# Pooled sums through 32-column stationary weights on four column strips, with transposes and copies one chunk behind

## What was changed

The pooling products are turned round: the weights (the reciprocal standard deviation on the rows of a batch, zero elsewhere, 128x32 for each group) are the stationary operand, and x is the moving one with 256 columns. Four groups of a chunk go to the four 32-column strips of the array and are summed over the eight chunks in one PSUM bank; a second product with one moving column sums the means to be subtracted. A chunk now holds groups i, i+8, i+16, i+24. The result, batches by features, is scaled, turned by two transposes and copied. The transposes of chunk i follow the pooling of chunk i+1 on TensorE, and those of the last two chunks are set between the router's products. VectorE also does the addition of chunk 4, and scales two chunks ahead. `acc` is filled by two DMAs of 2 MB at the end in place of eight of 512 KB. In `finish` the final stores count on the semaphore of the earlier ones.

```diff
-    pool_w = sb("pool_w", [P, NCH, 2, C, GB])
+    pool_w = sb("pool_w", [P, NG, T])
+    pooled, shift = sb("pooled", [P, D]), sb("shift", [P, 1])
...
-    psPool = psum[3][:, 0:DC * B].rearrange("p (c b) -> p c b", c=DC)
+    psPool, psShift = psum[3][:, 0:D], psum[1][:, 128:129]
+    psMean = psum[1][:, 256:512].rearrange("p (c b) -> p c b", c=DC)
...
+    by_chunk = lambda t: t[:, :].rearrange("p (j i d) -> p j i d", j=C, i=NCH)
+    x_c, q_c = by_chunk(x_all), by_chunk(q_all)
+    bn6_c, bn2_c, pool_c = (t[:, :, :].rearrange("p (j i) n -> p j i n", i=NCH) for t in (bn6, bn2, pool_w))
+    x3_out_c = x3_out.rearrange("p (j i) d -> p j i d", i=NCH)
+    xnT_c = xnT[:, :, 0:COLS].rearrange("p c (j i n) -> p c j i n", j=C, i=NCH)
+    ON_DVE = (0, NCH // 2, NCH - 1)
...
+            pool.memset(pool_w[:, :, :], 0.0).then_inc(pads_made, 1)
...
-            sp.wait_ge(pads_made, 1)
             for i in range(NCH):
                 wait_x3(sp, i)
-                sp.dma_start(x3_out[:, groups(i), :], x_all[:, rows(i)].rearrange("p (g d) -> p g d", d=D)) \
-                    .then_inc(m.x3_stored, 16)
-                if i > 0:
-                    sp.wait_ge(xn_copied, 2 * i)
-                    c = slice((i - 1) * C * P, i * C * P)
-                    sp.dma_start(m.acc[:, :, c], xnT[:, :, c]).then_inc(m.acc_seeded, 16)
+                sp.dma_start(x3_out_c[:, :, i, :], x_c[:, :, i, :]).then_inc(m.x3_stored, 16)
+            sp.wait_ge(pads_made, 2)
             sp.wait_ge(xn_copied, 2 * NCH)
-            c = slice((NCH - 1) * C * P, NCH * C * P)
-            sp.dma_start(m.acc[:, :, c], xnT[:, :, c]).then_inc(m.acc_seeded, 16)
+            for dc in range(DC):
+                sp.dma_start(m.acc[:, dc, 0:COLS], xnT[:, dc, 0:COLS]).then_inc(m.acc_seeded, 16)
             sp.wait_ge(m.x3_stored, 16 * NCH)
...
             def pool_rows(i):
                 pe.wait_ge(weights_done, i + 1)
-                for dc in range(DC):
-                    pe.matmul(psPool[:, dc, i * C * GB:(i + 1) * C * GB], m.ones[:, :],
-                              pool_w[:, i, 1, :, :].rearrange("p g b -> p (g b)"), start=True, stop=False)
-                    for g in range(i * C, (i + 1) * C):
-                        last = pe.matmul(psPool[:, dc, g * GB:(g + 1) * GB],
-                                         x_all[:, g * D + dc * P:g * D + (dc + 1) * P], pool_w[:, i, 0, g % C, :],
-                                         start=False, stop=(g % C == C - 1))
-                last.then_inc(pooled, 1)
+                for src, dst, n, ready in ((bn2_c, psShift, 1, shift_done), (x_c, psPool, D, pool_done)):
+                    for j in range(C):
+                        last = pe.matmul(dst[j * T:(j + 1) * T, :], pool_c[:, j, i, :], src[:, j, i, 0:n],
+                                         start=(i == 0), stop=(i == NCH - 1))
+                    if i == NCH - 1:
+                        last.then_inc(ready, 1)
...
-            for i in range(NCH - 1):
+            for i in range(NCH):
                 pool_rows(i)
-                for h in range(2):
-                    turn_rows(i, h)
-            pool_rows(NCH - 1)
-            turn_rows(NCH - 1, 0)
+                if 1 <= i < NCH - 1:
+                    for h in range(2):
+                        turn_rows(i - 1, h)
+            pe.wait_ge(pool_copied, 1)
+            for dc in range(DC):
+                last = turn(pe, psMean[:, dc, :], pooled[:, dc * P:(dc + 1) * P], m.ident[:, :])
+            last.then_inc(mean_turned, 1)
+            turn_rows(NCH - 2, 0)
...
-            turn_rows(NCH - 1, 1)
+            turn_rows(NCH - 2, 1)
             pe.wait_ge(hid_ready, 1)
             pe.matmul(psLg, hid[:, :], w2_sb[:, :], start=True, stop=False)
             pe.matmul(psLg, m.ones[0:1, :], b2_sb[:, :], start=False, stop=True).then_inc(lg_done, 1)
+            for h in range(2):
+                turn_rows(NCH - 1, h)
...
+            for i in range(NCH):
+                normalise(i)
+                if i > 0:
+                    for k in range(2 * i - 2, 2 * i if i < NCH - 1 else 2 * i - 1):
+                        copy_turned(k)
             act.wait_ge(m.router_loaded, 64)
             act.wait_ge(h_done, 1)
             act.activation(hid[:, :], psH, ACT.Tanh, bias=b1_sb[:, :]).then_inc(hid_ready, 1)
+            copy_turned(2 * NCH - 3)
             act.wait_ge(nmx_ready, 1)
             act.activation(ex[:, :], psLg, ACT.Exp, bias=nmx[:, :], accum_out=total[:, :]).then_inc(ex_ready, 1)
+            for k in range(2 * NCH - 2, 2 * NCH):
+                copy_turned(k)
             act.wait_ge(w_done, 1)
...
-            def pool_weights(i):
+            def weights(i):
                 dve.wait_ge(ag_done, i + 1)
                 dve.wait_ge(rstd_done, i + 1)
-                dve.scalar_tensor_tensor(out=norm[:, i, 1, :], in0=bn2[:, groups(i), 0], scalar=-1.0,
+                if i == 0:
+                    dve.wait_ge(pads_made, 1)
+                dve.tensor_tensor(pool_c[:, :, i, i * GB:(i + 1) * GB],
+                                  norm[:, i, 0, :].unsqueeze(2).to_broadcast([P, C, GB]),
+                                  m.batch_mask[:, :].unsqueeze(1).to_broadcast([P, C, GB]), ALU.mult).then_inc(weights_done, 1)
+                dve.scalar_tensor_tensor(out=norm[:, i, 1, :], in0=bn2_c[:, :, i, 0], scalar=-1.0,
                                          in1=norm[:, i, 0, :], op0=ALU.mult, op1=ALU.mult).then_inc(nmr_done, 1)
-                dve.wait_ge(nmr_done, i + 1)
-                dve.scalar_tensor_tensor(out=pool_w[:, i, :, :, :].rearrange("p a g b -> p (a g) b"),
-                                         in0=norm[:, i, :, :].rearrange("p a g -> p (a g)").unsqueeze(2)
-                                         .to_broadcast([P, 2 * C, GB]), scalar=1.0 / T,
-                                         in1=m.batch_mask[:, :].unsqueeze(1).to_broadcast([P, 2 * C, GB]),
-                                         op0=ALU.mult, op1=ALU.mult).then_inc(weights_done, 1)
 
             scale_q(0)
             add_here(0)
-            for i in range(1, NCH):
-                scale_q(i)
-                if i in ON_DVE:
-                    add_here(i)
-                moments(i - 1)
-                if i >= 2:
-                    pool_weights(i - 2)
-            moments(NCH - 1)
-            pool_weights(NCH - 2)
-            pool_weights(NCH - 1)
-            dve.wait_ge(pooled, NCH)
-            dve.tensor_copy(mean[:, :, :], psPool).then_inc(mean_copied, 1)
+            scale_q(1)
+            for i in range(NCH):
+                if i + 2 < NCH:
+                    scale_q(i + 2)
+                    if i + 2 in ON_DVE:
+                        add_here(i + 2)
+                moments(i)
+                if i >= 1:
+                    weights(i - 1)
+            weights(NCH - 1)
+            dve.wait_ge(shift_done, 1)
+            dve.tensor_copy(shift[:, :], psShift).then_inc(shift_copied, 1)
+            dve.wait_ge(pool_done, 1)
+            dve.wait_ge(shift_copied, 1)
+            dve.tensor_scalar(pooled[:, :], psPool, shift[:, :], 1.0 / T, ALU.subtract, ALU.mult).then_inc(pool_copied, 1)
+            dve.wait_ge(mean_turned, 1)
+            dve.tensor_copy(mean[:, :, :], psMean).then_inc(mean_copied, 1)
```

More of the change, by code:

```diff
@@ L72, in constants @@
     m.made = new.sem("made")
-    m.seen, m.pool_seen, m.sp_seen = (new.sem(n) for n in ("seen", "pool_seen", "sp_seen"))
+    m.seen, m.pool_seen = (new.sem(n) for n in ("seen", "pool_seen"))
     m.const_step = new.sem("const_step")
@@ L599, in middle @@
     NCH = NG // C
-    W = C * D
     QS = D // T
@@ L635, in middle @@
         psum[2][:, 0:E], psum[3][:, 0:NSLOT], psum[0][0:2, 0:NSLOT]
-    v_done, v_copied, m_done, s_ready, q_scaled, st_done, ag_done, rstd_done, nmr_done, weights_done, pooled, xn_done, \
+    v_done, v_copied, m_done, s_ready, q_scaled, st_done, ag_done, rstd_done, nmr_done, weights_done, pool_done, shift_done, shift_copied, pool_copied, mean_turned, xn_done, \
         xn_turned, xn_copied, pads_made, x3_by_pool, x3_by_dve, eps_added = (
             sem("r_" + n) for n in ("v_done", "v_copied", "m_done", "s_ready", "q_scaled", "st_done", "ag_done",
-                                    "rstd_done", "nmr_done", "weights_done", "pooled", "xn_done", "xn_turned",
+                                    "rstd_done", "nmr_done", "weights_done", "pool_done", "shift_done", "shift_copied",
+                                    "pool_copied", "mean_turned", "xn_done", "xn_turned",
                                     "xn_copied", "pads_made", "x3_by_pool", "x3_by_dve", "eps_added"))
@@ L647, in middle @@
                                     "w_copied", "steps"))
-    groups = lambda i: slice(i * C, (i + 1) * C)
-    rows = lambda i: slice(i * W, (i + 1) * W)
-    ON_DVE = (0, NCH - 1)
+    by_chunk = lambda t: t[:, :].rearrange("p (j i d) -> p j i d", j=C, i=NCH)
[4 more added lines that the diff above has]
```

(60 more changed lines are left out.)

## What the kernel has to compute

```python
def attn(x, Wq, Wk, Wv):
    ...
    return S[None, :, :] * Q

def ffn(x, W1, b1, W2, b2, Wa, Wb):
    pooled = x.mean(axis=1)
    h = jnp.tanh(pooled @ W1 + b1)
    logits = h @ W2 + b2
    probs = jax.nn.softmax(logits, axis=-1)
    top_p, top_i = jax.lax.top_k(probs, TOP_K)
    top_w = top_p / top_p.sum(axis=-1, keepdims=True)
    ...
    for e in range(N_ZONES):
        z = jax.nn.gelu(x @ Wa[e]) @ Wb[e]
        zone_outputs = zone_outputs + z * w[:, e, None, None]
    return x + zone_outputs

x = x + xattn(layernorm(x), ctx, ...)
x = x + attn(layernorm(x), ...)
x = x + ffn(layernorm(x), ...)
```

## The kernel as it stood

| What | Value |
|---|---|
| median of 3 runs | 1013.62 us (1011.69 to 1014.47) |
| the profiled execution, its own time | 1013.17 us |
| its span in the trace | 1011.4 us |
| mean granted TensorE clock (1.00 is 2.4 GHz) | 0.946 |
| busy share: TensorE, weight loads, VectorE, ScalarE, GpSimd | 93%, 78%, 55%, 56%, 47% |
| first and last work of `middle` | 279 and 358 us |
| first matrix product of `experts` | 368.59 us |

### Profiler output for the unedited kernel

How to read it: one execution, slowest core, us unless ns; L and a number is a source line. 1 busy time by engine, 2 the same in 40 slices (tenths; PEclk the granted TensorE clock), 3 DMA queues, 4 the chain that set the end, 5 groups by cost and what they waited for, 6 DMA issues and landing times. The chain is left out here.

```text
span 1011.4 us, 20762 instructions
## 1 busy us (share of the span) xinstructions
PE 939.1 (93%) x5784; PEld 786.1 (78%) x5784; DVE 556.5 (55%) x1437; ACT 568.9 (56%) x1074; POOL 474.6 (47%) x765
## 2 busy tenths in 40 slices
PE   6899999999859659999999999999999999998895
PEld 5678778878649548888888888888888888888885
DVE  1466666666584343554455555455555445566665
ACT  3366556656425346665566665566666556666650
POOL 3122222222163036665655666555666565577750
PEclk9899999999955569999999999999999999999998
DMA  8754445444015252333322333322233322355556
GB/s 280 234 160 166 144 144 166 158 140 142 1 65 185 83 167 84 106 105 108 98 83 83 98 108 104 105 83 83 83 107 102 114 92 84 113 160 166 165 179 217
DMA packets 85225, 128.08 MB, mean 127 GB/s; under 512 B 3906, under 2 KB 58306, under 8 KB 85186
## 3 DMA queue, kind: packets, MB, share of 16 engines
q1 hardware_dynamic: 85186, 127.62, 39.7%
HBM read 115.02 MB, written 8.39 MB: 122 GB/s over the span
## 5 line engine op out<-in xcount | busy, mean ns | idle before, releaser
L1113 DVE TENSOR_TENSOR h_lo<-pair,h_hi 128x512 fp32r<-128x512 f32 (+1 forms) x256 | 153.2, 612 | 284.1 <-ACT pair L1084 150.6
L1083 ACT ACTIVATE h_hi<-pair 128x512 fp32r<-128x512 f32 (+1 forms) x256 | 137.6, 538 | 234.2 <-PE pair L1148 234.2
L1000 POOL TENSOR_TENSOR wa_lo<-raw_a,wa_hi 128x1024 fp32r<-128x1024 f32 x62 | 150.1, 2422 | 158.0 <-ACT wa_hi L1074 158.0
L1161 PE MATMUL pair<-h_hi,wb_hi 128*128 128x512 f32 (+1 forms) x512 | 185.9, 363 | 10.8 <-DVE h_lo L1113 10.8
L1148 PE MATMUL pair<-x_hi,wa_hi 128*128 128x512 f32 (+1 forms) x512 | 185.0, 361 | 10.6 <-DVE x_lo L1129 10.6
L1148 PE MATMUL pair<-x_lo,wa_hi 128*128 128x512 f32 (+1 forms) x512 | 184.6, 361 | 0.0
L1148 PE MATMUL pair<-x_hi,wa_lo 128*128 128x512 f32 (+1 forms) x512 | 184.6, 361 | 0.0
L1161 PE MATMUL pair<-h_hi,wb_lo 128*128 128x512 f32 (+1 forms) x512 | 184.0, 359 | 0.0
L1161 PE MATMUL pair<-h_lo,wb_hi 128*128 128x512 f32 (+1 forms) x512 | 183.9, 359 | 0.0
L1000 POOL TENSOR_TENSOR wb_lo<-raw_b,wb_hi 128x1024 fp32r<-128x1024 f32 x55 | 144.6, 2647 | 18.1 <-ACT wb_hi L1074 18.1
L1084 ACT ACTIVATE pair<-pair 128x512 f32<-128x512 f32 (+1 forms) x256 | 136.5, 533 | 0.0
(11 more groups left out here) (201 smaller groups left out, 1276.2 us busy)
## 6 DMA issues: line engine op xcount, KB each, us to landing
acc<-in_ctx_dram SPq DMA_DIRECT2D x32, 1024.0 KB
raw_a<-in_L_ffn_Wa_dram SPq DMA_DIRECT2D x64, 512.0 KB, 3.4
raw_b<-in_L_ffn_Wb_dram SPq DMA_DIRECT2D x64, 512.0 KB, 3.8
x_all<-in_x_dram SPq DMA_DIRECT2D x8, 512.0 KB, 6.8
xnT<-in_ctx_dram SPq DMA_DIRECT2D x32, 128.0 KB
out_dram<-x_all SPq DMA_DIRECT2D x8, 512.0 KB, 4.0
acc<-xnT SPq DMA_DIRECT2D x8, 512.0 KB, 3.2
x_rest<-out_dram SPq DMA_DIRECT2D x1, 1536.0 KB, 9.5
```

The source lines that it names most:

```text
L1000: eng.tensor_tensor(part_of(k, wa_s[q][1], wb_s[q][1]), part_of(k, raw_a, raw_b), part_of(k, wa_s[q][0], wb_s[q][0]).bitcast(F32), ALU.sub ...
L1083: act.activation(h_s[fc % 4][0][:, 0:w], hidden, ACT.Gelu_apprx_tanh).then_inc(gelu_done[fc], 1)
L1113: dve.tensor_tensor(lo, psH[fc % 4][:, 0:w], hi.bitcast(F32), ALU.subtract).then_inc(h_lo[fc], 1)
L1161: last = pe.matmul(psZ[r][dc][:, 0:w], wb_s[r][a][:, fc, dc * P:(dc + 1) * P], h_s[fc % 4][b][:, 0:w], start=(fc == 0 and n == 0), stop=(f ...
```

## On the chip

Run time went down by 2.1%.

| | before | changed |
|---|---|---|
| median | 1014.05 us (4 runs) | 992.40 us (990.05 to 992.90, 4 runs) |
| ratio, 95% interval | | 0.9788 [0.9776, 0.9800] |
| span of the profiled execution | 1011.4 us | 990.6 us |
| first matrix product of `experts` | 368.59 us | 347.64 us |

A forecast was written before the change was run, and what follows sets the result against it. TensorE's pooling at half clock was taken as the pace; cutting it brings the means from 339.5 to 320, 19.5 us earlier, net 19 with ScalarE's possible hold of the tanh: 994.6 us, 989.5 to 1000.5 in 8 cases of 10.

The forecast's parts named there:

- The terms that the prediction put behind the last weights: End of the pooling stage, after weights at 317: pooling 1.5, scaling 0.4, two transposes 0.6, copy 0.5 us; means at 320.
- the extra addition: Chunk 4's addition in the pooling stage: costs VectorE 1.2 us, frees GpSimd for 2.4; last weights left at 317.
- TensorE's price for a chunk: Pooling stage at half clock: a chunk falls from 5.87 us to about 3.4, under the other engines' 3.81.
- The feared loss of up to 2 us: Router's tanh: ScalarE's normalising and copying of the last chunks may hold it for up to 2 us.
- The rival that would have made it slower: Expert weights queue behind both 2 MB `acc` copies until 372 at 92 GB/s: 1027 us; slower given 0.03.

## Afterwards

### Why the prediction was right

The forecast was 994.6 us (989.5 to 1000.5), by taking TensorE's pooling off the pace of the stage; 992.4 us was measured, 0.9788 of the time before [0.9776, 0.9800].

**The main cause.** Before the change, TensorE set the pace of this stage with 5.87 us a chunk, at a granted clock of 0.50 (1.2 GHz), while VectorE and GpSimd needed 3.8. The means came 22.2 us after their last weights. Now they come 2.7 us after them, because a chunk on TensorE takes about 3.2 us even at the half clock (1.2 us of pooling, 1.97 of transposes). The terms that the prediction put behind the last weights (pooling, scaling, two transposes and a copy, 3.0 us) measured 2.9. With the turned pooling alone the kernel took 996.35 us, 16.7 us under the 1013.00 of before on the same chip; with the new order and the extra addition alone it took 1014.32 and gained nothing.

**TensorE's price for a chunk.** The prediction put the pooling at 4 us before and some 1.5 after, at half the clock. Measured: 1.2 at half the clock, 0.7 at the full one (from the first product's start to the last one's end). It took the half clock as a given and did not ask what made the pooling cost 4 us; the runs add this. The 4 us were not the price of the 128-column weight loads as such, but of these loads at 1.2 GHz: with four moving columns the stage stayed at a granted clock of 0.50, though TensorE was busy for all of the time. With the same loads and the moving side padded with zeros to 128 columns the clock was 1.00 from 298 us on, a chunk took 3.4 us, and the kernel 995.75 us. So there were two ways out of the same bound: a shorter chunk at half the clock, or the old chunk at the full clock. The change takes the first and gets part of the second (mean clock 0.80 from 296 to 320 us).

The Trainium skill, page "TensorE: Matmul & The Clock Gate", section "Part 1: The HAM clock gate", says that activity of the array releases the throttle. This case qualifies it: with four-column products the clock stayed at 0.50 while the profile shows TensorE busy for 18.00 of 18.00 us (320 to 338 us, before), and with full-width weights and 256-column products it was 1.00 at 4.00 of 4.00 us (304 to 308 us).

**The strips.** Four products on strips took 0.62 us at a clock of 1.00. With weights padded to full width, one product after another, they took 1.97, and the kernel 998.53 us, with TensorE the pace again: the means came 8.8 us after their last weights, in place of 2.7. The strips are thus worth about 6 us here. The Trainium skill, page "TensorEngine Tiling (Array Packing)", section "When to Use Tiling", advises just this swap of operands with column tiles for a narrow moving side, four tiles where the narrow side is 32 wide. The trace agrees that the four tiles pay: the products took 3.2 times as long without them.

**Order.** The prediction gave the deferred transposes no term of their own. With the turned pooling alone the kernel took 996.35 us, with the new order and the extra addition besides 992.4: 4 us, or 5 by the ratios to the kernel before on each chip (0.9837 and 0.9788). In the old order the last pooling stood behind transposes that waited for ScalarE, and started 3.5 us after its weights were ready; in the new one it waited 0.7. With the old pooling the new order gained nothing (1014.32 us), and with the padded products it took 999.36 us where the old order took 995.75. In both of these runs TensorE idled for 2 us between the first two poolings, because the transposes that had filled this time come later and the second chunk's weights came late: VectorE's extra addition started just behind one of GpSimd's and took 3.3 us in place of 1.2. What the order does there without that addition is not shown.

**The extra addition.** The prediction charged VectorE 1.2 us, freed GpSimd of 2.4 and left the last weights at 317. The addition is worth nothing: with it back on GpSimd the kernel took 992.51 us. VectorE's 1.22 us were as priced, but GpSimd's own addition beside it took 3.40 us in place of 2.36, so GpSimd was freed of 1.3 and not of 2.4. The last weights were ready at 314.7, 2.3 us earlier than forecast, and that is why the means came 21.9 us earlier and not 19.5. Of the 2.3 us, 1.1 is an earlier start of the stage, which varies by almost 3 us between the traces, so it is luck; the cause of the rest is not shown.

**ScalarE and the tanh.** The feared loss of up to 2 us did not come: the tanh starts 3.05 us after the means are copied, before it was 3.12. ScalarE does hold the tanh, by 2.3 us now (from 318.37, when the hidden layer's products end, to 320.65) and by 1.6 before, but those products take 0.62 us now, and 1.12 before.

**The rival that would have made it slower.** The two copies of 2 MB into `acc` were to hold up the expert weights until 372 us at 92 GB/s. Issued at 323.6, the later one landed 14.8 us after its issue, at 339.0, so they moved 4 MB in some 15 us. What is left of the rival: the weight loads were issued 2.0 us after the slot weights were copied, 1.3 before, and the first product came another 0.3 later, 1 us in all. The first part goes with the copies: it was 1.7 to 2.1 us in the five traces in which they were still under way when the slot weights were copied, and 1.25 or 1.26 us in the three in which they had landed, among them the turned pooling alone with the same two copies. No run changes the copies alone. The other 0.3 us does not go with them: with the addition back on GpSimd and the same copies the first product came 8.5 us after the loads were issued, in the kernel before 8.8.

### What to carry to other kernels

A TensorE that is busy all the time is not at its peak: read the granted clock of the stage beside its busy share, and ask what its products do with the clock before pricing them. Where narrow products follow full-width weight loads, making the narrow side the stationary one on strips, or merely padding the moving side with zeros, each took the engine off the pace here (996.35 and 995.75 us, from some 1013); the padding is a few lines. Test a new order and a shift of work between engines apart: together with the extra addition the order gave 4 us with the turned pooling and nothing with the old one, and what each did there had to be read from the traces.

### What was unexpected in the hardware

- The zero columns were nearly free: at a clock of 0.50 the first eight products of 128 columns were followed by the next product after 1.87 us (293.83 to 295.70, padded moving side), those of four columns after 1.70 us (293.96 to 295.66, kernel before). At a clock of 1.00 it was 0.89 to 1.00 us with 128 columns.
- When VectorE and GpSimd add at the same time, the one that starts second takes nearly as long as both. In the changed kernel VectorE started 0.03 us ahead and took 1.22 us, and GpSimd took 3.40 in place of 2.36. With the new order and x stationary GpSimd started 0.11 us ahead (old pooling) or 0.17 us (padded) and took 2.35 and 2.37, and VectorE took 3.33 and 3.27 in place of 1.22. So moving additions between the two freed little.
- One-column products on strips are not free: eight records took 0.24 us at a clock of 1.00, against 0.62 for those of 256 columns; at full width 0.95 against 1.97.
